# A static order laid out anew: the first block's late Q projections, and the order of layer norm statistics

**Trace summary.** How to read it: one execution, slowest core, us unless ns; L and a number is a source line. 1 busy time by engine, 2 the same in 40 slices (tenths; PEclk the granted TensorE clock), 3 DMA queues, 4 the chain that set the end, 5 groups by cost and what they waited for, 6 DMA issues and landing times.

```text
span 1351.3 us, 21179 instructions; the slowest of 8 cores (1344.8 to 1351.3 us)
## 1 busy us (share of the span) xinstructions
PE 1240.6 (92%) x6612; PEld 525.5 (39%) x6612; DVE 804.4 (60%) x1322; ACT 804.1 (60%) x1126; POOL 36.0 (3%) x66
## 2 busy tenths in 40 slices
PE   2889899999958999997999999989999999889995
PEld 1444333333313533332445333333543333445443
DVE  5865234554657655469696554787855558880055
ACT  4755468777763766756557667574676856612212
POOL 1010110000000000000000000000000000000000
PEclk9999999999999999998999999989999999889998
DMA  9966879999995323226572222167531323694425
GB/s 231 240 181 149 155 79 142 133 142 118 134 180 123 99 81 101 95 82 176 179 195 106 79 86 98 56 201 233 121 129 71 106 82 109 203 268 167 176 83 166
DMA packets 115842, 187.67 MB, mean 139 GB/s; under 512 B 55550, under 2 KB 93444, under 8 KB 104840
## 3 DMA queue, kind: packets, MB, share of 16 engines
q1 hardware_dynamic: 87304, 156.77, 37.9%
q0 software_dynamic: 28416, 29.41, 18.7%
HBM read 178.86 MB, written 45.09 MB: 166 GB/s over the span
## 4 chain that ended last, share of the span: by engine, by line
PE 81%; DVE 7%; issue 4%; DMA 4%; ACT 3%; DVEq 0%; ACTq 0%; POOL 0%; SPq 0%; POOLq 0%
PE PS L1038 17%; PE PS L1102 16%; PE PS L1118 15%; PE PS L1024 9%; PE PS L1059 8%; PE PS L885 4%; PE PS L1082 3%; DMA HT<-SG 2%; DMA VV<-Ws 2%; PE PS L1135 2%; PE PS L1159 2%; ACT EB L1652 1%; PE PS L930 1%; PE PS L909 1%; DVE EB L1372 1%
## 5 line engine op out<-in xcount | busy, mean ns | idle before, releaser
L1652 ACT ACTIVATE EB<-PS 128x1024 bf16<-128x1024 f32 x512 | 502.8, 1020 | 254.4 <-PE PS L1024 229.7
L1372 DVE TENSOR_TENSOR EB<-EB,DP 128x1024 bf16<-128x1024 bf16 x512 | 349.4, 688 | 262.5 <-ACT EB L1652 260.2
L1038 PE MATMUL PS<-EB,VV 128*128 128x512 bf16 x1024 | 310.5, 387 | 25.7 <-DVE EB L1372 23.6
L1102 PE MATMUL PS<-HT,RG 128*128 128x256 bf16 (+1 forms) x1408 | 251.9, 326 | 9.8 <-DMA HT<-SG 7.4
L1118 PE MATMUL PS<-RG,H 128*128 128x512 bf16 x1024 | 240.1, 379 | 0.0
L1102 PEld LDWEIGHTS PS<-HT,RG 128*128 128x128 bf16 x1408 | 137.5, 99 | 120.8 <-issue 28.5
L1024 PE MATMUL PS<-QP,KT 64*128 64x512 bf16 x1024 | 157.9, 387 | 14.0 <-ACT EB L1652 13.5
L1038 PEld LDWEIGHTS PS<-EB,VV 128*128 128x128 bf16 x1024 | 76.9, 98 | 188.5 <-issue 149.5
L1118 PEld LDWEIGHTS PS<-RG,H 128*128 128x128 bf16 x1024 | 99.1, 98 | 124.2 <-issue 6.7
L1690 ACT ACTIVATE H<-PS,sm 128x256 bf16<-128x256 f32 (+1 forms) x122 | 70.4, 577 | 91.6 <-PE PS L1102 90.3
L1446 DVE TENSOR_TENSOR Y<-PS,Y 128x512 f32<-128x512 f32 x64 | 44.0, 688 | 91.9 <-PE PS L1118 91.5
(11 more groups left out here) (142 smaller groups left out, 973.8 us busy)
## 6 DMA issues: line engine op xcount, KB each, us to landing
RG<-wcW SPq DMA_DIRECT2D x64, 1024.0 KB, 5.1
RG<-wcWo SPq DMA_DIRECT2D x8, 1024.0 KB, 8.4
wcW<-W1a POOLq DMA_DIRECT2D x8, 1024.0 KB, 22.0
wcW<-W2a POOLq DMA_DIRECT2D x8, 1024.0 KB, 21.4
Y<-x1sp SPq DMA_DIRECT2D x16, 512.0 KB, 7.6
RG<-wcS SPq DMA_DIRECT2D x8, 1024.0 KB, 7.1
out<-Y SPq DMA_DIRECT2D x16, 512.0 KB, 4.0
XT<-x1sp SPq DMA_DIRECT2D x12, 512.0 KB, 3.5
```

The costliest lines, as they stand in the source:

```text
L1038: m = te.matmul(K.bank(4 + hh), K.v_weights(uc, 2 * p + hh), K.eb(n)[:, 512 * hh:512 * hh + 512], start=uc == 0, stop=uc == 15, skip_group ...
L1102: m = te.matmul(K.bank(P.bank_of[key])[:, 0:nn], as8(K.slot(kk))[:, dc, 128 * fc:128 * fc + 128], K.HT[:, 512 * dc + lo:512 * dc + lo + nn ...
L1372: ve.tensor_tensor(eb3, eb3, dp, ALU.mult).then_inc(S.pm, 1)
L1652: sc.activation(K.eb(n), K.PS[:, 1024 * sl:1024 * sl + 1024], AF.Exp, bias=-12.0, scale=1.0).then_inc(S.exp, 1)
```

**Old kernel.**

| what | before |
|---|---|
| time, median of 3 (lowest to highest) | 1354.61 us (1354.09 to 1356.09) |
| profiled execution: time, span of its slowest core | 1352.91 us, 1351.3 us |
| spans of the 8 cores | 1344.8 to 1351.3 us |
| PE busy | 1240.6 us, 92% |
| DVE busy, ACT busy | 804.4 us, 804.1 us (60% each) |
| mean granted TensorE clock | 0.972 to 0.977 of full speed |
| share of the chain that ended last | PE 81%, DVE 7%, issue 4%, DMA 4%, ACT 3% |

**Reference program.**

```python
    x = x + 0.5 * _L0_ffn_ref(_layernorm(x, axis=-1), ...)
    x = x + _L0_attn_ref(_layernorm(x, axis=-1), ...)
    x = x + 0.5 * _L0_ffn_ref(_layernorm(x, axis=-1), ...)
...
    # _L0_attn_ref: 16 heads of 64; the exponent of (q k - scale * distance) / 8, softmax over keys
        x_attn = _attention(tokens, Wq, bq, Wk, bk, Wv, bv, Wo, bo, dist_scale)
        x = _layernorm(tokens + x_attn, ln1_g, ln1_b)
        y = jax.nn.relu(x @ W1 + b1) @ W2 + b2
        z = _layernorm(y + x, ln2_g, ln2_b)
        return z
...
    # _L0_ffn_ref
        out_shared = _sq_relu(xf @ Ws1) @ Ws2
        prob = jnp.trunc(prob)      # routed experts count only where a weight is truncated to 1
```

**Change tried.** It alters only how `Plan` lays out the order; no instruction's shape or arithmetic changes. Of Q for later blocks, two projections instead of three are placed with each head pair's K, ten instead of six behind the bias row, among them those of the second block for head pairs 4 to 7. The head start of the fills in the first block goes from 40 to 0. The layout's latency of scores goes from 0.63 to 0.49 us, and exponents and products no longer wait for the end of the one before them (their engine still runs one after the other). The statistics lose their fixed order; once a `stat_a` is begun, no other begins ahead of its `stat_b`. Ties are broken by the order of creation, and the last block's residual reload also waits for an earlier one.

```diff
-            behind = [("scores", n - n % 2)] + ([("exp", n - 1)] if n else []) + ([("pv", n - 4)] if n > 3 else [])
+            behind = [("scores", n - n % 2)] + ([("pv", n - 4)] if n > 3 else [])
             self.op(("exp", n), {"ACT": 1.018}, behind, 3)
-            self.op(("mul", n), {"DVE": 0.69}, [("exp", n)] + ([("mul", n - 1)] if n else []), 3)
+            self.op(("mul", n), {"DVE": 0.69}, [("exp", n)], 3)
...
+        later = [(p, tq) for p in range(4) for tq in (1, 2, 3)] + [(p, tq) for p in range(4, 8) for tq in (2, 3)]
         for p in range(1, 8):
             for tq in range(4):
                 proj("k", p, tq)
             proj("q", p, 0)
-            if p < 7:
-                for tq in range(1, 4):
-                    proj("q", p - 1, tq)
+            for q in later[2 * p - 2:2 * p]:
+                proj("q", *q)
...
-        for tq, p in ((2, 6), (3, 6), (2, 7), (3, 7)):
-            proj("q", p, tq)
+        for q in later[14:]:
+            proj("q", *q)
         self.y_after = xn2[-1]
-        for p in (6, 7):
+        for p in range(4, 8):
             proj("q", p, 1)
...
-        order = [("l1", 0), ("l1", 1), ("l1", 2), ("l1", 3), ("l2", 0), ("l2", 1), ("l3", 0), ("l2", 2), ("l3", 1),
-                 ("l2", 3), ("l3", 2), ("l3", 3)]
-        for what, tt in order:
-            first = {"l1": ("wo_out", b, tt, 1), "l2": ("dn_out", b, 1, 1, tt), "l3": ("z", b, tt)}[what]
-            before = [("stat_b",) + self.stat_order[-1]] if self.stat_order else []
-            self.stat_order.append((what, b, tt))
-            self.op(("stat_a", what, b, tt), dv(0.69), [first] + before, 2)
-            self.op(("stat_b", what, b, tt), dv(0.99), [("stat_a", what, b, tt)], 2)
+        for tt in range(4):
+            for what, first in (("l1", ("wo_out", b, tt, 1)), ("l2", ("dn_out", b, 1, 1, tt)), ("l3", ("z", b, tt))):
+                self.op(("stat_a", what, b, tt), dv(0.69), [first], 2)
+                self.op(("stat_b", what, b, tt), dv(0.99), [("stat_a", what, b, tt)], 0)
...
-                self.op(("x1_again", b, tt), {"SP": 1.8}, [("scores", 510)], 25, late=4.0)
+                self.op(("x1_again", b, tt), {"SP": 1.8}, [("scores", 510), ("x1_again", 2, 3)], 25, late=4.0)
...
-        head, ahead = 40, 60
+        head, ahead = 0, 60
...
-                    return done(o, t + 0.63)
+                    return done(o, t + 0.49)
...
+                if e == "DVE" and state["open"]:
+                    mine = [o for o in mine if o.name[0] != "stat_a"]
+                    if not mine:
+                        continue
...
-                o = min((o for o in mine if o.ready <= t + 1e-9), key=lambda o: (o.ready + o.rank, str(o.name)))
+                o = min((o for o in mine if o.ready <= t + 1e-9), key=lambda o: (o.ready + o.rank, o.seq))
...
+                if o.name[0] in ("stat_a", "stat_b"):
+
+                    state["open"] = o.name[0] == "stat_a"
```

More of the change, by code:

```diff
@@ L340, in __init__ @@
         self.missing = 0
+        self.seq = 0
         self.ready = 0.0
@@ L362, in __init__ @@
         self.freed_by = {}
-        self.stat_order = []
         self.attention()
@@ L376, in op @@
         o = Op(name, dict(on), list(behind), rank, late)
+        o.seq = len(self.ops)
         self.ops[name] = o
@@ L652, in run @@
         self.bank_by = {6: None, 7: None}
-        state = {"f": 0, "s": 0, "v": 0, "bank": None, "wide": False}
+        state = {"f": 0, "s": 0, "v": 0, "bank": None, "wide": False, "open": False}
         self.freed = {}
```

**Forecast.** TensorE, busy for 92% of the span, was taken to bound the kernel. 1354.6 us minus 10 us gained in block 0 plus 2 us lost at layer norms gave about 1346 us, range 1335 to 1357 us.

**After the run.** Run time stayed within half a per cent, up by 0.21%.

The changed kernel takes 1357.62 us against 1354.66 us (medians of 18 runs each); the ratio is 1.0021, with a 95% interval of 1.0013 to 1.0029. It is slower by some 3 us. In some executions of either kernel the cores of a die run at a lower clock and take some per cent longer; the ratios leave those out.

A forecast was written before the change was run, and what follows sets the result against it.

The forecast's parts named there:

- a gain of 8 to 12 us: End of block 0's attention: 8 to 12 us of some 17 us TensorE idle time was expected back.
- What bounds block 0: End of block 0's attention: projections run out near 368 us, then TensorE idles, some 17 us with the edges.
- the new places of the Q projections: End of block 0's attention: four more Q projections would fill TensorE's idle time, 4 x 1.73 = 6.9 us.
- the dropped head start: Block 0: without the head start of 40 matmuls, more projections remain for the attention's end; no size of its own.
- the shorter score length: Layout of block 0: a shorter score length leaves more projections for the attention's end; no size of its own.
- My strongest way to the other side: Late residual load stalls block 0's output projection, three blocks' layer norm stretches widen 3 us each: near 1359 us; slower: 0.18.
- The charge of 2 us for the later blocks: Fills blocked by a layer norm: the layout queues too much attention ahead of them, costing 2 us in all, net.
- what freer statistics return: Layer norm stretches: a return from freer statistics, already netted in the 2 us charge; no size of its own.

**Why the prediction was wrong.**

I forecast 1346 us, a gain of 8 to 12 us at the end of the first block's attention against a loss of 2 us elsewhere (1354.6 - 10 + 2, exactly 1346.6); the kernel came out 3 us slower. Two terms of that sum were mis-sized: the gain was 5.9 us, and the loss in the later blocks 10.1 us. A block is 512 query tokens; its end, below, is the start of VectorE's last addition of a down-projection result in it. Block 0 ended at 626.4 us before and at 620.5 us after. Point by point:

**What bounds block 0: right.** At the end of block 0's attention TensorE had run out of projections and starved, by my count for some 17 us. There was more to be had than the 8 to 12 us that I allowed: with the landing times of four transfers in the layout raised to the measured ones, the changed kernel ended block 0 at 610.1 us, 16.3 us before the old end, and TensorE's idle time from 340 to 450 us fell to about 8 us, from about 21 us before (medians over the cores).

**What makes the gain: mostly wrong.** I gave it first to the new places of the Q projections, four more of them at the end (6.9 us), and to the dropped head start, and only then to the shorter score length. Places and head start alone left block 0 at 627.6 us and the kernel at a ratio of 1.0014. The gain needs the shorter attention lengths of the layout, which is the order of every engine's instructions as it is played through with assumed lengths when the kernel is built (scores ready after 0.49 in place of 0.63 us, exponents and products untied): they alone moved the end of block 0 to 620.3 us, and with the old lengths put back in the changed kernel it was again at 626.2 us. The code gives a reason that fits: whenever scores are not yet ready, the layout takes a projection, so a longer latency lets the projections run ahead of attention and run out early. With the landing times of before, block 0 ended at 620.3 and 620.5 us with the short lengths and at 626.2 to 627.6 us with the old ones; with the measured landing times, at 610.1 and 612.3 us with the short lengths and at 635.3 us with a latency of 0.97 us. But the lengths are not all of it. With them alone VectorE had no such wait as the next point tells of, and yet block 0 ended 10 us later than in the changed kernel freed of that wait (620.3 against 610.1 us). So other parts of the change, or the order that came with the mended landing times, help beside short lengths; which of them was not tried.

**The size of the gain: 5.9 us, not 8 to 12.** VectorE stood 8.7 to 11.1 us on all eight cores at one addition, which prepares a residual tile (rows that are added back behind the second layer norm, read again from DRAM) and waited for that tile to land. Four attention products stood behind it in VectorE's queue, and on the slowest core TensorE waited 8.06 us for them. With old lengths in place, in the changed kernel as with the Q projections alone, the same addition also lies inside block 0's attention and does not wait (0.1 us at most); it takes the short lengths and the other parts together to put it ahead of its load. The load came behind three transfers of the output projection's bias row of 7.9 to 9.5 us each, which the layout had counted as 3 us. Raising those landing times to the measured ones brought the ratio from 1.0021 to 0.9956. My strongest way to the other side had the right surroundings, slow loads at the end of the block's attention, but named the wrong victim: I had the output projection wait for its residual rows. Its end at 1359 us lies near the measured time in part by luck, though its 3 us for each later block were about right (4.1, 2.7 and 3.3 us).

**The charge of 2 us for the later blocks: the larger of the two mis-sized terms.** I had seen that the layout would believe a pair of score groups faster than the measured 3.04 us and queue too much attention ahead of matmuls that wait for a layer norm, and priced it at 2 us, net of what freer statistics return. Blocks 1 to 3 lost 10.1 us, or 7.4 us with the 2.7 us that the end gains. Short lengths alone made the kernel 1.0% slower (1367.45 us), with 5.6 to 6.7 us lost in each of the three blocks; with the old lengths put back the changed kernel took 1346.96 us (ratio 0.9959). The mechanism holds for the changed kernel in part: 14 exponents in place of 11 before lie ahead of block 1's first up projection, which comes 30.6 in place of 27.7 us after the first output projection. It does not hold for the short lengths alone: there this stretch takes 25.5 us, and TensorE instead stands 5.0 to 5.1 us in blocks 1 and 2 beside the mixture, for one normalisation of the softmax. The freed statistics, with the new breaking of ties and the later residual reload of the last block, cost nothing: with them and without short lengths, blocks 1 and 2 are 3.9 and 1.5 us shorter than with the Q places alone, the end 3.1 us.

**The main cause of the measured outcome** is thus the shorter attention lengths in the layout of blocks 1 to 3. With the landing times as measured, keeping the short lengths for block 0 alone brought the kernel from a ratio of 0.9956 to 0.9845 (1333.16 us), some 15 us. The early placing of one addition in block 0 is the second cause, worth some 9 us (1.0021 to 0.9956). Without either one the change was faster: with the old lengths everywhere at a ratio of 0.9959, with the landing times as measured at 0.9956. Why a given length gives a given block stays partly open: 0.49 us made the later blocks long through different waits in different kernels, and the pair at its measured 3.04 us made blocks 1 and 2 short (254.8 and 254.9 us) with 13 exponents ahead of the up projection, 0.63 us made them as short (254.6 and 254.7 us) with 8.

**What to carry to other kernels.**

In a layout that is fixed at build time, a length is not only a description: it decides who goes first, and the same number can be good in the stage where TensorE's other matmuls are always ready (block 0 here) and bad in the stage where they wait for a layer norm (the later blocks), so fit and test it per stage. An operation that waits for a transfer blocks everything behind it in its engine's queue, so give transfers the landing time that the trace shows under load in that stage, and place work that is needed late, late. When a change has several parts and moves the time little, compare stage by stage before believing that nothing happened: here -5.9, +10.1 and -2.7 us hid in a change of 3 us. And when a part alone and the whole are slow in the same block, look whether they are slow at the same wait: here they were not.

**What the runs showed of the hardware.**

Small transfers can be slow. The bias row's transfers carry 1 KB each, in pairs, and took 7.9 to 9.5 us from issue to landing where the queues' share was 1.0 to 1.1. The Trainium skill, page "DMA: Bandwidth & Descriptors", section "Anatomy of one DMA — SWDGE (gpsimd) path", gives a fixed cost of about 2.0 us plus the bytes, for transfers issued by GpSimd; an estimate by it would be some 2 us here. These transfers were issued by SyncE among weight copies and took four to five times that, so the figure does not carry over to them. The measured times are the ones to plan with.

A transpose by DMA that SyncE issued behind two weight loads of 1 MB took 5.9 to 7.7 us to land on the eight cores, against 3.1 us for the same transpose issued ahead of such loads.

The wait of 11.1 us on VectorE at the end of the first block's attention also cost TensorE's clock: while TensorE stood for 8.06 us, the granted clock fell from 1.00 to 0.50. Over the 20 us behind 380 us it was 0.67 in the mean, with projection matmuls at 0.43 in place of 0.22 us each.
